# Cross-attention with instance norm: TensorE's attention steps issued two at a time

**Profiler page.** One profiled execution on the slowest core, in us unless ns is written; L12 is line 12 of the kernel. 1 busy time (PEld: TensorE's weight loads), 2 busy tenths in 40 slices (PEclk: granted clock), 3 DMA queues, 4 the chain that ended last, 5 costly groups with the idle time before them and its releaser, 6 DMA issues.

```text
span 2898.2 us, 47726 instructions
## 1 busy us (share of the span) xinstructions
PE 2807.7 (97%) x11136; PEld 1339.2 (46%) x11136; DVE 2411.4 (83%) x4162; ACT 1712.4 (59%) x3012; POOL 1920.4 (66%) x920
## 2 busy tenths in 40 slices
PE   7999999899999999999999999999999999999995
PEld 5888887644333333333333333333333333333331
DVE  6555555588999999999999999999999999999997
ACT  4333333266666666666666666666666666666664
POOL 1000000068888888888888888888888888888884
PEclk9999999999999999999999999999999999999997
DMA  7666667333443343333433433333433333333342
GB/s 256 227 227 217 221 226 243 113 86 101 103 105 103 103 103 103 103 103 103 103 103 103 103 103 103 103 103 103 103 103 103 103 103 103 103 103 103 103 104 80
DMA packets 203159, 360.99 MB, mean 125 GB/s; under 512 B 70960, under 2 KB 123312, under 8 KB 203120
## 3 DMA queue, kind: packets, MB, share of 16 engines
q1 hardware_dynamic: 203120, 360.52, 43.8%
HBM read 190.26 MB, written 101.97 MB: 101 GB/s over the span
## 4 chain that ended last, share of the span: by engine, by line
PE 63%; DVE 7%; issue 5%; ACT 5%; DMA 0%; DVEq 0%; ACTq 0%; SPq 0%
PE pv L866 29%; PE qk_max L138 18%; PE score L850 14%; DVE negmax L154 4%; DVE x_sb L1048 2%; ACT L930 1%; ACT probs L930 1%; ACT L961 1%; DVE probs L1004 1%; PE qk_max L880 1%; PE pv L145 1%; ACT std L961 1%; DVEq L150 0%; DMA recip<-recip_rows 0%; DMA v_sb_<-v_rows 0%
## 5 line engine op out<-in xcount | busy, mean ns | idle before, releaser
L930 ACT ACTIVATE probs<-score 128x512 f32<-128x512 f32 x2048 | 1108.1, 595 | 781.5 <-PE score L850 777.4
L154 DVE TENSOR_REDUCE negmax<-qk_max 128x1 f32<-128x512 f32 x2048 | 1362.8, 681 | 188.1 <-PE qk_max L138 185.0
L866 PE MATMUL pv<-probs,vv_sb 128*64 128x512 f32 x4096 | 1105.5, 618 | 0.0
L1117 POOL TENSOR_TENSOR probs<-probs 128x1024 f32<-128x1024 f32 x252 | 608.0, 2413 | 590.1 <-PE pv L866 587.5
L138 PE MATMUL qk_max<-k_sb,q_sb 97*128 97x512 f32 x2048 | 906.7, 449 | 21.3 <-DVE negmax L154 18.4
L138 PEld LDWEIGHTS qk_max<-k_sb,q_sb 97*128 97x128 f32 x2048 | 379.1, 187 | 785.0 <-issue 355.0
L1122 POOL TENSOR_TENSOR added<-probs 128x1024 f32<-128x1024 f32 x252 | 618.5, 2455 | 141.5 <-DVE probs L1004 124.7
L850 PE MATMUL score<-q_sb,k_sb 99*128 99x512 f32 x2048 | 658.5, 400 | 14.1 <-ACT probs L930 7.5
L1004 DVE TENSOR_REDUCE probs<-probs 128x128 f32<-128x384 f32 x1024 | 594.1, 581 | 0.0
L850 PEld LDWEIGHTS score<-q_sb,k_sb 99*128 99x128 f32 x2048 | 388.5, 190 | 87.0 <-ACT probs L930 32.1
L866 PEld LDWEIGHTS pv<-probs,vv_sb 128*64 128x64 f32 x4096 | 202.6, 134 | 410.2 <-issue 356.1
(11 more groups left out here) (71 smaller groups left out, 1938.6 us busy)
## 6 DMA issues: line engine op xcount, KB each, us to landing
q_sb<-q_hi SPq DMA_DIRECT2D x256, 128.0 KB
k_sb<-k_hi SPq DMA_DIRECT2D x256, 128.0 KB
raw<-x SPq DMA_DIRECT2D x32, 512.0 KB, 6.8
raw<-kv SPq DMA_DIRECT2D x32, 512.0 KB, 3.4
q_hi<-out_hi SPq DMA_DIRECT2D x32, 512.0 KB, 2.7
q_lo<-out_lo SPq DMA_DIRECT2D x32, 512.0 KB, 4.0
k_hi<-out_hi SPq DMA_DIRECT2D x32, 512.0 KB, 2.7
k_lo<-out_lo SPq DMA_DIRECT2D x32, 512.0 KB, 3.5
```

The source lines that it names most:

```text
L154: dve.tensor_reduce(self.negmax2[:, j % 2, half, n:n + 1], self.qk_max[:, bank, :], AX_X, ALU.max, negate=True).then_inc(self.max_taken, 1)
L866: mm = pe.matmul(pv[64 * n:64 * n + 64, half, :], vv_sb[:, j, kt, :], probs[:, (2 * j + half) % 4, kt, :], start=(m % 4 == 0), stop=(m % 4 ...
L930: act.activation(probs[:, (2 * j + half) % 4, 2 * (m % 4) + n, :], score[:, bank_of(2 * MACROS * j + 2 * m + n), :], ACT.Exp, scale=SCALE) ...
L1117: pool.tensor_tensor(exps[:, 3:5, :], exps[:, 3:5, :], exps[:, 5:7, :], ALU.add).then_inc(last_added, 1)
```

**Old kernel.**

| what | value |
|---|---|
| median of 3 runs (lowest to highest) | 2899.2 us (2897.59 to 2900.64) |
| profiled execution: span (its own time isn't listed apart) | 2898.2 us |
| mean granted TensorE clock, share of full speed | 0.992 |
| PE busy | 2807.7 us (97%), 11136 instructions |
| VectorE busy | 2411.4 us (83%), 4162 instructions |
| ScalarE busy | 1712.4 us (59%), 3012 instructions |
| GpSimd busy | 1920.4 us (66%), 920 instructions |

**Reference program.**

```python
q = einsum('oc,bct->bot', Wq, x) + bq      # k, v likewise from kv
attn = softmax(where(mask, (q * d**-0.5) @ k, -inf))     # per head, 1024 x 1024
mean = attn @ v
ex2  = attn @ (v * v)
std  = sqrt(relu(ex2 - mean * mean))
xn   = masked_instance_norm(x, mask)
out  = (xn * std + mean) * mask
```

**Patch.** TensorE takes the steps in pairs. It issues the scores and the two maximum tiles of step `m`, then those of step `m + 1`, and then the PV of the two steps before. The turn follows the PV at `m = 2`. The row sums at steps 6 and 7 are made together, after the PV, with the maximum tiles behind them. VectorE's additions of exponentials come two steps later in its order.

```diff
+            def two_products(g, j, m):
+                products(g, j, m)
+                products(g, j, m + 1)
+
             def body(g):
                 for j in range(GH):
-                    for m in range(MACROS):
-                        scores(g, j, m)
+                    for m in range(0, MACROS, 2):
                         with_sums = j == 0 and m >= SUMS_AT and exists(g - 1)
-                        if with_sums:
-                            sums(g - 1, m - SUMS_AT, TILES_PER_GROUP * g + before_in_bank(SUM_TILE[m - SUMS_AT]) + 1)
-                        elif has_head(g, j + 2):
-                            mx.max_tile(pe, g, j + 2, m, 0)
+                        for i in (m, m + 1):
+                            scores(g, j, i)
+                            if not with_sums and has_head(g, j + 2):
+                                mx.max_tile(pe, g, j + 2, i, 0)
+                                mx.max_tile(pe, g, j + 2, i, 1)
                         if m:
-                            products(g, j, m - 1)
+                            two_products(g, j, m - 2)
                         elif j:
-                            products(g, j - 1, MACROS - 1)
+                            two_products(g, j - 1, MACROS - 2)
                         elif exists(g - 1):
-                            products(g - 1, GH - 1, MACROS - 1)
+                            two_products(g - 1, GH - 1, MACROS - 2)
                         if m == 2 and has_head(g, j + 1):
                             mx.turn(pe, g, j + 1)
                         if with_sums:
-                            pe.wait_ge(sums_taken, 2 * g - 1 + m - SUMS_AT)
-                            mx.max_tile(pe, g, j + 2, m, 0)
-                        if has_head(g, j + 2):
-                            mx.max_tile(pe, g, j + 2, m, 1)
+                            for i in (m, m + 1):
+                                sums(g - 1, i - SUMS_AT, TILES_PER_GROUP * g + before_in_bank(SUM_TILE[i - SUMS_AT]) + 1)
+                            for i in (m, m + 1):
+                                pe.wait_ge(sums_taken, 2 * g - 1 + i - SUMS_AT)
+                                mx.max_tile(pe, g, j + 2, i, 0)
+                                mx.max_tile(pe, g, j + 2, i, 1)
...
-                        if m >= 2 and m < 6:
-                            add_first(g, j, 0, m - 2)
-                        if m >= 6:
-                            add_first(g, j, 1, m - 6)
-                        if m < 2 and (j or exists(g - 1)):
-                            add_first(g if j else g - 1, (j - 1) % GH, 1, m + 2)
+                        if m >= 4:
+                            add_first(g, j, 0, m - 4)
+                        if m < 4 and (j or exists(g - 1)):
+                            add_first(g if j else g - 1, (j - 1) % GH, 1, m)
```

More of the change, by code:

```diff
@@ L901, in body @@
                         if with_sums:
-                            pe.wait_ge(sums_taken, 2 * g - 1 + m - SUMS_AT)
-                            mx.max_tile(pe, g, j + 2, m, 0)
-                        if has_head(g, j + 2):
-                            mx.max_tile(pe, g, j + 2, m, 1)
+                            for i in (m, m + 1):
[4 more added lines that the diff above has]
+                                mx.max_tile(pe, g, j + 2, i, 1)
             over_groups(pe, body)
-            products(LAST, GH - 1, MACROS - 1)
+            two_products(LAST, GH - 1, MACROS - 2)
             for half in range(2):
@@ L1066, in body @@
                                 mx.take_rows(dve, g, j + 1, half)
-                        if m >= 2 and m < 6:
-                            add_first(g, j, 0, m - 2)
-                        if m >= 6:
-                            add_first(g, j, 1, m - 6)
-                        if m < 2 and (j or exists(g - 1)):
-                            add_first(g if j else g - 1, (j - 1) % GH, 1, m + 2)
-                        if is_last(g) and j >= LATE and m == 5:
+                        if m >= 4:
+                            add_first(g, j, 0, m - 4)
+                        if m < 4 and (j or exists(g - 1)):
+                            add_first(g if j else g - 1, (j - 1) % GH, 1, m)
+                        if is_last(g) and j >= LATE and m == 7:
                             add_late(j, 0)
-                        if is_last(g) and j > LATE and m == 1:
+                        if is_last(g) and j > LATE and m == 3:
                             add_late(j - 1, 1)
@@ L1085, in _ @@
             over_groups(dve, body)
-            for n in range(2, 4):
+            for n in range(4):
                 add_first(LAST, GH - 1, 1, n)
```

**Predicted.** It took VectorE to bound the changed attention stage: 16.5 + 2.65 + 1.2 us, about 20.3 instead of 18.0 us per head, over 126 heads 290 us more. It predicted 3190 us, range 3060 to 3310.

**Effect.** Run time went up by 22.4%.

The changed kernel takes 3549.5 us (median of 4 runs, 3543.5 to 3555.6), the kernel before 2899.1 us: ratio 1.2243, 95% interval 1.2225 to 1.226. It is 650 us slower.

What follows compares the result with a forecast made beforehand.

Steps and rivals of the forecast that it cites:

- the wait for the turn: Attention stage, once per head: VectorE idles from the first maximum tile's reduction to the turned rows, 2.65 us.
- the gain on TensorE: Attention stage: pairing halves TensorE's switches between two kinds of matmul, saving about 0.22 us per pair, 0.9 us per head.
- the other idle time: Attention stage: VectorE's idle time at the other bursts and the row sums, estimated at 1.2 us per head.
- 16.5 us of work: Attention stage: VectorE's work per head without its idle time, read from the trace before as about 16.5 us.

**Why the prediction was right in its direction and too small in its size.**

**Main cause.** TensorE issues the turn (the transposition of a head's maxima) only behind four maximum tiles and two steps of PV, while VectorE stands at the turned rows with nothing else to do in its order. With the turn alone moved between the two steps, the changed kernel took 3042.0 instead of 3549.5 us: 508 of the 650 us lost. VectorE's idle time before the rows fell from 361.5 to 1.5 us.

**Right: the wait for the turn.** The forecast summed 0.33 us to the PV, twice 1.01 for the PV and 0.3 for the turn to 2.65 us per head. The trace has 2.85 us (86.1 us in 30.2 heads). The chain behind it was read rightly: the fourth maximum tile needs the bank of the first, so VectorE can't be behind when it comes to the rows, and nearly every head pays: the list of waits has 127 of them, for 128 heads.

**Right, but not kept: the gain on TensorE.** The forecast saw 0.22 us saved per pair of steps, as TensorE changes half as often between the matmuls of the scores and those of PV. Where a pair of the changed kernel is not held up, the distance from one start of the scores to the next shows it:

```profile
1808.25 0.73 PE L850 MATMUL score<-q_sb,k_sb 99*128 99x512 f32 x2
...
1810.43 1.94 PE L866 MATMUL pv<-probs,vv_sb 128*64 128x512 f32 x8
...
1812.30 0.73 PE L850 MATMUL score<-q_sb,k_sb 99*128 99x512 f32 x2
```

That is 4.05 us, against 2 x 2.15 = 4.30 us before, a gain of 0.25 us. But the new waits between TensorE and VectorE cost more than that. Even with the turn and the row sums put in better places the kernel took 2988.7 us, 89 more than before.

**Wrong: the other idle time.** The forecast added up a head as VectorE's 16.5 us of work, 2.65 us for the turn and 1.2 us for its idle time "at the other bursts and at the row sums": 20.3 us. The step that failed is the term of 1.2 us. It measured 2.75 us before the maximum reductions and 1.54 us before the row sums, 4.3 us. With 16.0 us of work and 2.85 us for the turn that makes 23.2 us per head, 5.2 us more than the 18.0 before, and 5.2 us x 126 heads is about the 650 us. The term was even below what VectorE had idled there without the pairs: 53.3 us before the maximum reductions in 38.8 heads, 1.4 us per head. It was an estimate without a row behind it. The whole kernel agrees: VectorE's idle time grew by 354 us before the rows, 176 before the maximum reductions and 173 before the row sums, and its work fell by 52 us, together 651 us.

**What was left out of that term: the clock.** The forecast let every matmul take what it had taken. But a wait of VectorE becomes a wait of TensorE, and behind such waits the granted clock of TensorE could fall. At one turn it was 1.00 in 9 us in which TensorE waited 0.50, 0.80 and 1.11 us, and 0.53 in the 3.6 us behind them. A pair's PV then took 3.58 instead of 1.94 us, and VectorE waited for it again. With score matmuls repeated in TensorE's waits behind the turn, and the wait for the turn left as it was (353 us), the clock rose from 0.893 to 0.968 and the time fell by 186 us, about 1.5 us per head. VectorE's idle time before the maximum reductions fell to 1.6 us per head and that before the row sums to 1.1. So about half of the 3.1 us by which the term was too small is the clock. The Trainium skill (TensorE: Matmul & The Clock Gate, "What's actually happening") says that activity is what releases the throttle and that there are two rates, 2.4 and 1.2 GHz; the stretches at 1.00 and 0.53 agree.

**Second: the row sums.** The forecast had them inside the same 1.2 us. Made for two steps in a row behind the PV, they let VectorE idle 188.3 us in all, 15.2 us before. Put back step by step they gave back 101 us in the changed kernel, and 53 us (3042.0 to 2988.7) where the turn had already been moved.

**Not seen: the additions.** The forecast has no term for VectorE's additions two steps later. Alone, in the kernel before, they cost 40 us (2939.7 us). GpSimd's totals come later and the row sums wait for them, 14.5 us in TensorE's list of waits. And VectorE's small products for the reciprocals now fall beside an addition of GpSimd and take 64.3 instead of 14.4 us in all, of which shorter products elsewhere give back 34. How the 40 us divide between the two was not tested.

**What to carry to other kernels.**

Batching the steps of one engine also batches what the others get from it. For each engine with a fixed order, ask what it stands at while the longer batch runs: a small operation that another engine needs (here a transposition of 0.27 us) belongs ahead of the long part of a batch, not behind it. Count the buffers against the batch: with four tiles on three banks, the fourth waits for the reduction of the first in every batch. What that costs by itself was not separated here; by estimate it is at most 49 us of the 650. Start an idle-time term from what the trace before already has for it: here 1.4 us per head before the reductions, which the longer batch raised to 2.75. And when waits are added to TensorE, don't cost its matmuls at the old speed; repeating matmuls whose result is overwritten anyway in the waits is a cheap test of how much the clock makes.

**What the runs showed of the hardware that was not expected.**

- The clock is worth less than its share. A mean of 0.893 over 3545.7 us is (1 - 0.893) x 2 x 3545.7 = 759 us at the lower of the two levels, with the repeated matmuls (1 - 0.968) x 2 x 3362.7 = 215 us. Half of the difference of 544 us would be 272 us; 186 us came back. A likely reason, not tested, is that TensorE waits in a part of that time at either clock; the 1134 added matmuls may also have cost something. By the Trainium skill (TensorE: Matmul & The Clock Gate, "Terms") the penalty is the throttled time times (1 - K/N), which at half rate gives the same estimate of 272 us; the measured 186 us decides.
- A product of VectorE took several times as long beside GpSimd. The 128x32 product for the reciprocals has a median of 427 ns in the kernel before and 1787 ns in the changed one. In the changed kernel's timeline it ends just behind GpSimd's addition:

```profile
1812.55 2.38 POOL L1121 TENSOR_TENSOR probs<-probs 128x1024 f32<-128x1024 f32 x1
...
1813.19 1.79 DVE L1040 TENSOR_TENSOR recip_m<-recip_c,mask_c 128x32 f32<-128x32 f32 x1
```

  The addition ends at 1814.93 us, the product at 1814.98. The Trainium skill (SBUF — State Buffer, "SBUF: two separate sides") says that the two engines share a pair of ports as an exclusive lock that is held for the whole instruction, for a VectorE operation with two inputs in SBUF against a GpSimd operation that reads SBUF; this trace agrees. The later additions are enough to bring it about: with them alone the median is 2423 ns. How much of the 650 us it makes was not measured.
